# Softmax sums of the VectorE units taken in two steps, the first on GpSimd

### What is the reference?

```python
# B = 16 batches, 112 queries, 375 keys, 16 heads of 16
x = x + tanh(g_xattn) * xattn(layernorm(x), ctx)
x = x + tanh(g_ffn) * ffn(layernorm(x))      # one shared and eight routed experts, top 2

def xattn(input, ctx):
    q = heads(input @ Wq + bq)
    k, v = heads(ctx @ Wkv + bkv)
    scores = einsum('bhqd,bhkd->bhqk', q, k) / sqrt(16)
    attn = softmax(scores, axis=2)            # over the queries
    return merge(einsum('bhqk,bhkd->bhqd', attn, v)) @ Wo + bo
```

### What was edited?

For the units of kind B, GpSimd adds the left 56 query columns of each head to the right 56 into a new buffer of 125 by 8 by 56, and VectorE sums that buffer instead of the exponentials. There are two such buffers. VectorE waits for the addition. On GpSimd the addition for unit 1 stands between `scale_v` of units 0 and 1, the one for unit 3 behind the layernorm rows L1000, and the one for unit 5 behind L1060.

```diff
         zeros = late.take(P, E)
+        half = [late.take(KR, HG, TQ // 2) for _ in range(2)]
...
+        half_done = sem("half_done")
...
                 if KIND[u] == "B":
-                    nc.vector.tensor_reduce(zz[u % 2], prob[ring(par, u)], AX.X, ALU.add).then_inc(sum_done, 1)
+                    dve.wait_ge(half_done, split(n + 1))
+                    nc.vector.tensor_reduce(zz[u % 2], half[split(n) % 2], AX.X, ALU.add).then_inc(sum_done, 1)
                     dve.wait_ge(sum_done, split(n + 1))
...
+            def fold_sums(b, u, par):
+                n = 6 * b + u
+                pool.wait_ge(exp_done, n + 1)
+                wait(pool, sum_done, split(n) - 1)
+                nc.gpsimd.tensor_tensor(half[split(n) % 2], prob[ring(par, u)][:, :, 0:TQ // 2], prob[ring(par, u)][:, :, TQ // 2:TQ], ALU.add
+                                        ).then_inc(half_done, 1)
...
                 if attend:
                     scale_v(b, 0, s.par)
+                    fold_sums(b, 1, s.par)
                     scale_v(b, 1, s.par)
...
                     normalise(b + 2, s.par)
                 if attend:
+                    fold_sums(b, 3, s.par)
                     scale_v(b, 3, s.par)
...
                     nc.gpsimd.tensor_scalar(xn2[npar], x2[npar], mv2[:, 0:1], rstd2, ALU.subtract, ALU.mult).then_inc(xn2_ready, 1)
+                if attend:
+                    fold_sums(b, 5, s.par)
                 if 0 <= b < 3:
                     rstd_first(b + 1)
```

### Where does the old version spend its time?

The page is one execution under the profiler, slowest core; times in us unless marked ns, Lnnn a source line. Parts: engine busy times, 40 slices in busy tenths (PEclk is TensorE's granted clock), DMA queues, the critical chain, the costliest instruction groups (busy, mean ns, idle before and its releaser), DMA issues.

```text
span 693.5 us, 13135 instructions
## 1 busy us (share of the span) xinstructions
PE 647.2 (93%) x4043; PEld 473.0 (68%) x4044; DVE 314.8 (45%) x579; ACT 333.9 (48%) x1302; POOL 202.3 (29%) x281
## 2 busy tenths in 40 slices
PE   4899999999999999979996999999999999999997
PEld 3344444444444444426894999999999999998996
DVE  1988888999988889884201000000000000000072
ACT  2667777777777777763130433333334333342230
POOL 2434544444444444431573000000000000001771
PEclk9999999999999999997999899999999999999999
DMA  8414921111111110005464555554555545540352
GB/s 214 136 46 136 311 75 45 45 45 45 46 45 46 45 52 16 4 12 183 135 187 152 202 194 179 165 204 166 186 184 165 205 166 179 192 151 30 94 152 67
DMA packets 40299, 84.97 MB, mean 123 GB/s; under 512 B 5365, under 2 KB 26562, under 8 KB 35650
## 3 DMA queue, kind: packets, MB, share of 16 engines
q1 hardware_dynamic: 36384, 76.76, 33.7%
q0 software_dynamic: 3072, 7.34, 3.5%
q10 hardware_dynamic: 802, 0.36, 0.2%
HBM read 67.93 MB, written 16.52 MB: 122 GB/s over the span
## 4 chain that ended last, share of the span: by engine, by line
PE 64%; DVE 9%; POOL 9%; ACT 7%; issue 7%; DMA 3%; ACTq 0%; SPq 0%; POOLq 0%; DVEq 0%
PE bank L613 18%; PE bank L626 17%; PE bank L404 8%; ACT W L685 6%; PE bank L457 6%; DVE work L808 5%; POOL slots_d L1070 4%; POOL W L1076 4%; PE bank L415 4%; PE bank L506 4%; PE bank L499 2%; DMA work<-in_bv 2%; PE bank L604 1%; PE bank L576 1%; PE bank L443 1%
## 5 line engine op out<-in xcount | busy, mean ns | idle before, releaser
L685 ACT ACTIVATE W<-bank,work 125x112 f32<-125x112 f32 x384 | 129.7, 369 | 13.5 <-DVE work L808 11.7
L613 PE MATMUL bank<-work,W 128*128 128x128 f32 x1120 | 132.3, 277 | 0.0
L613 PEld LDWEIGHTS bank<-work,W 128*128 128x128 f32 x1120 | 129.5, 194 | 0.1
L957 DVE TENSOR_TENSOR work<-bank,b_s 128x256 f32<-128x256 f32 x35 | 14.9, 425 | 247.5 <-PE bank L626 247.5
L626 PE MATMUL bank<-W,work 128*128 x560 | 126.5, 379 | 0.0
L755 ACT ACTIVATE work<-bank,b_s 128x128 f32<-128x128 f32 x280 | 79.8, 368 | 75.5 <-PE bank L613 75.5
L404 PE MATMUL bank<-W 64*125 64x448 f32 x384 | 98.8, 590 | 16.8 <-ACT W L685 15.0
L626 PEld LDWEIGHTS bank<-W,work 128*128 128x128 f32 x560 | 103.8, 190 | 12.7
L1076 POOL DMA_INDIRECT W<-y_d,slot_i x32 | 31.2, 974 | 275.6 <-DMA y_d<-work 266.1
L808 DVE TENSOR_REDUCE work<-bank 125x8 f32<-125x896 f32 x96 | 103.0, 1073 | 13.8 <-PE bank L404 13.1
L685 ACT ACTIVATION_READ_ACCUMULATOR W<-bank,work 125x1 f32 x384 | 85.3, 222 | 0.0
(11 more groups left out here) (105 smaller groups left out, 633.6 us busy)
## 6 DMA issues: line engine op xcount, KB each, us to landing
W<-in_w SPq DMA_DIRECT2D x35, 1024.0 KB, 4.7
W<-in_w SPq DMA_DIRECT2D x32, 256.0 KB, 3.5
W<-in_ctxT SPq DMA_DIRECT2D x16, 375.0 KB, 3.0
slots_d<-W SPq DMA_DIRECT2D x1, 4480.0 KB, 17.7
work<-slots_d SPq DMA_DIRECT2D x35, 128.0 KB, 2.0
y_d<-work SPq DMA_DIRECT2D x35, 128.0 KB, 1.7
WS<-in_ws SPq DMA_DIRECT2D x4, 512.0 KB, 5.7
xall<-in_x SPq DMA_DIRECT2D x4, 448.0 KB, 13.9
```

The lines of the kernel that those rows point to most:

```text
L613: last = mm(Hp[par][:, f // 4, (f % 4) * P:(f % 4 + 1) * P], W1[par][:, c * FF + f * P:c * FF + (f + 1) * P], xT[par][:, c, :], start=(c = ...
L685: last = nc.scalar.activation(prob[ring(s.par, u)][:, hh, :], S[u % 2][:, hh // 4, (hh % 4) * TQ:(hh % 4 + 1) * TQ], ACT.Exp, bias=mx[u % ...
```

### What were the times without the change?

| what | value |
|---|---|
| profiled execution, its time | 695.52 us |
| its span | 693.5 us |
| granted TensorE clock, mean | 0.985 |
| busy over the span: TensorE, VectorE, ScalarE, GpSimd | 93%, 45%, 48%, 29% |
| busy of the 280 us from 20 to 300 us (attention): TensorE, VectorE, ScalarE, GpSimd | 260.36, 252.20, 202.56, 127.15 us |
| distance of two batches in the chain that ended last (L457 at 148.12 and 166.16 us) | 18.04 us |

### What did the forecast say?

The prediction took TensorE and VectorE to bound the attention together; 15 batches times 2.4 us, or 36 us, on 695 gave 731 us, range 718 to 745.

### Did it help?

Slower: a run takes 7.4% more time than it did.

| | before | after |
|---|---|---|
| median | 694.76 us (4 runs, 694.48 to 696.49) | 745.99 us (4 runs, 745.36 to 747.13) |
| ratio, 95% interval | | 1.074 [1.0717, 1.0762] |
| profiled execution: time, span | 695.52, 693.5 us | 745.36, 743.4 us |
| distance of two batches, most of them | 18.04 us | 21.15 us |

A forecast was written before the change was run, and what follows sets the result against it.

The forecast's parts named there:

- The direction: Whole kernel: slower by over 0.3%, given a chance of 0.91.
- the two delays: Unit 3's shortened sum 1.6 us late; at unit 5's products TensorE loses 2.5 us, the first delay included.
- TensorE and VectorE bound the kernel together: In the attention, each is busy for over nine tenths of a batch's 18.04 us.
- The addition takes 1.2 us: GpSimd's addition of 448 columns should take 0.93 to 1.27 us; 1.2 was taken.
- Unit 3's sum is through 1.6 us late: GpSimd is in a layernorm until 143.04, so the shortened sum ends at about 144.9 instead of 143.29.
- At unit 5's products TensorE has lost 2.5 us: GpSimd's scaling ends at 153.7, TensorE wants it at about 151.2; the 2.5 us include unit 3's delay.
- Everything behind shifts: Behind unit 5's products, all later work moves with the 2.5 us lost there.
- 15 batches times 2.4, or 36 us: The sum of the loss over all batches, added to 695 us to give 731 us.
- Unit 1 gains nothing: The sum of unit 1 has slack, so the change gains nothing there.
- The rival, 687 us by VectorE's relief: GpSimd's additions slide into its idle time, 15 times 0.5 us is gained; chance of faster by over 0.3%: 0.05.

### Why the prediction fell short, though most of its mechanism held

A batch of 18.04 us has six units of keys, and in units 1, 3 and 5 VectorE makes the sums. The main cause of the 51.2 us: the sums of units 3 and 5 wait for additions that GpSimd starts only behind its own layernorm rows, and VectorE's order passes the delay on to TensorE. Three numbers carry this. With VectorE's sums simply halved (the right 56 columns left out) and nothing added, the kernel took 695.14 us against 694.99: the relief is worth nothing. With the additions made and read by nobody it took 698.45: GpSimd's work costs 3.5 us. With the additions moved ahead of the layernorm rows it took 715.74 against 693.74: 22 us for the handover, so 29 us for the queue.

The forecast was 731 us, 718 to 745, slower; measured 745.99. The direction and the two delays held; how the delay is carried on, the last batch and the clock did not, and the time lies just past the range.

- **TensorE and VectorE bound the kernel together.** VectorE's busy time does not: the halved sums took 1.3 us a batch off it and the batch stayed at 18.04 us. What held is that its order passes delays on to TensorE.
- **The addition takes 1.2 us.** It took 1.13. Held.
- **Unit 3's sum is through 1.6 us late, since GpSimd is in a layernorm.** The sum ended at 182.60, its batch's layernorm began at 179.56, so 3.04 us later; before, these were 143.29 and 141.82, 1.47 us apart. 1.57 us late: held. It reached TensorE a little smaller, since the scores behind the subtraction had some 0.2 us to spare: in a batch at the full clock the key projections began 10.44 us after the maximum of unit 3 (143.75, 133.31) instead of 9.08 (148.05, 138.97), 1.36 us later. With the addition for unit 3 alone such a batch was 1.37 us longer, and the kernel took 727.98 us.
- **At unit 5's products TensorE has lost 2.5 us.** From there the batch is read in two parts. From the scores of unit 2, right behind these products, to the maximum of unit 3 it was 157.01 - 151.66 = 5.35 us before and 197.85 - 191.97 = 5.88 after. The whole batch at the full clock grew by 3.11, so up to these scores 3.11 - 0.53 = 2.6 us were lost. Held, a little low, and the sum then used 2.4.
- **"Everything behind shifts", by the same amount.** This step failed. TensorE shifted by 2.6 us there, but VectorE's maximum and subtraction of unit 1 by more, and with them ScalarE's exponential: against TensorE's scores of unit 2 it began 0.21 us earlier before (151.45, 151.66) and 0.91 us later after (192.88, 191.97). It stands ahead of the copies of K in ScalarE's order. Before, the first copy of K was begun 1.28 us ahead of the V projection, and the projection followed straight on TensorE's other work:

```profile
151.45 0.95 ACT L690 ACTIVATE W<-W 125x896 f32<-125x896 f32 x1 [0.21 <-DVE W L814]
...
152.31 1.02 ACT L715 ACTIVATE W<-bank,small 128x375 f32<-128x375 f32 x2
...
153.59 0.61 PE L506 MATMUL bank<-W 128*125 128x256 f32 x2
```

  After, the copy is what it waits for last:

```profile
192.88 0.95 ACT L692 ACTIVATE W<-W 125x896 f32<-125x896 f32 x1 [2.33 <-DVE W L816]
...
193.74 1.02 ACT L717 ACTIVATE W<-bank,small 128x375 f32<-128x375 f32 x2
...
194.35 1.99 PE L508 MATMUL bank<-W 128*125 128x256 f32 x8 [0.28 <-ACT W L717]
```

  That is the 0.53 us. With the copies of K put first in ScalarE's order, the distance of two batches at the full clock fell from 21.15 to 20.69.
- **"15 batches times 2.4, or 36 us".** The mis-sized term. From the first to the last of 15 like points the spans differ by 43.7 us: 12 steady distances of 3.11 give 37.3, the first two 3.4, batches at a lower clock 3.0, for which the forecast had no term. From the last of these points to the end it was another 6.6 us, where 2.4 were counted: 5.4 of them up to the first products of the routed layer (321.00 and 369.73 us), and 1.2 behind that, where the kernel with the halved sums is 1.1 us longer too, so that these need not come from the change. From 300 to 370 us TensorE's products waited 7.3 us for GpSimd's scaling; before, from 270 to 322 us, 2.7.
- **Unit 1 gains nothing.** Its sum came early enough not to be in the chain. Nothing contradicts it; it was not run alone, and the 0.20 us between the 2.91 us of the other two and the 3.11 of the whole change were not followed up.
- **The rival, 687 us by VectorE's relief.** It fell with the halved sums: 1.3 us a batch less on VectorE, and the same 18.04 us. Its sum counted 0.5 us a batch, one of the three sums, and not all of them.

### What carries over to other kernels?

An engine that is 90% busy need not be worth relieving: ask which wait ends last, and test the relief alone, by leaving the work out, before paying for it with a handover. A handover to an engine that is mostly idle costs what stands ahead of it in that engine's order at that moment, here a 1.22 us layernorm row twice a batch, as well as the work itself. When a delay is carried on, follow it on every engine's order and not on the bounding one alone: the delayed exponential here held up an unrelated copy, and the last batch lost more than the others, 5.4 us against 3.1.

### What was not expected of the hardware?

In some batches TensorE's granted clock fell after a wait of under 2 us, and in others with the same wait it did not. The same batch in two places of the kernel after the change:

```profile
131.83:152.98 21.15, 17.36 (x112) 8.36 (x115) 14.84 (x26) 13.03 (x59) 11.83 (x17) 1.00 0.12 36
152.98:175.23 22.25, 19.93 (x112) 9.58 (x115) 14.97 (x27) 13.15 (x59) 12.41 (x18) 0.85 0.11 37
```

In both TensorE had idled 1.87 us for `x2`. In the kernel before, from 40 to 300 us, no wait of TensorE was longer than 1.5 us, and the granted clock was 1.00 in every stretch of it. A third batch shows the fall close by, the idle stretch, what followed it, and what came next:

```profile
181.50:183.30 1.80, 0.00 (x0) 0.00 (x0) 1.29 (x4) 1.37 (x9) 0.67 (x2) 1.00 0.84 309
183.80:187.00 3.20, 3.20 (x15) 1.00 (x14) 3.13 (x7) 0.83 (x1) 0.83 (x3) 0.52 0.00 0
187.00:197.00 10.00, 9.54 (x62) 5.14 (x60) 6.60 (x12) 7.53 (x36) 5.50 (x8) 1.00 0.04 11
```

For 3.2 us the granted clock is 0.52, close to the lower of its two levels, 1.2 GHz instead of 2.4. This batch was no longer than the first, 21.15 us: TensorE lost the time where it would have waited for GpSimd's scaling anyway, for which it idled 0.19 us here and 1.00 in the first. In the batch of 22.25 us the low stretch reached on into the K projection, and 1.1 us were lost. With the addition for unit 3 alone, where the products of unit 5 are not held up, low batches lost up to 2.6 us. Why some batches kept the full clock after the same wait, no run here tells.
